# Batch 0's fourth key stack issued directly behind its third, and the last two weights' loads behind the query stacks, in a two-layer cross-attention kernel on eight cores

## The chip, the cores and the metric

The kernel runs on the 8 cores of one Trainium2 chip. Every core runs the same program on its own four of the 32 batches and nothing is exchanged between cores. The metric is the device time in microseconds of the slowest core. Engines are named as in the profile: PE is TensorE, PEld its weight loads, DVE is VectorE, ACT is ScalarE, POOL is GpSimd, SP is SyncE. SPq and POOLq are DMA-issuing instructions on SP and on POOL.

## What is computed

Two cross-attention layers follow each other. Queries are the 112 rows of x, the context has 375 tokens of 512 features, and there are 20 heads of width 16.

```
# layer 0, per batch
text, ip = ctx[:77], ctx[77:]                     # 77 text and 298 image tokens
q = x @ Wq0;  text_out = softmax(q_h k_text_h / 4) v_text_h
text_probs = softmax(q k_text / 4)                # over all heads together
sem = (text_probs @ text) @ ip.T / 4
ip_out = (softmax(q_h k_ip_h / 4 + 0.5 sem) * spatial_mask) v_ip_h
x = (text_out + ip_out) @ Wo0 + b0 + x
# layer 1: the last 8 tokens are the image tokens, with a box mask
q = x @ Wq1;  x = (softmax(q k_text / 4) v_text
                   + softmax(q k_ip / 4 + mask) v_ip) @ Wo1 + b1 + x
```

Float32 operands of the projections and of the scores are split in two parts of a shorter format, hi and lo, and a product is made of three matmuls (hi·hi, hi·lo, lo·hi).

## The kernel before

The whole program is written out as one list of steps, `ORDER` (line 51). A step's name is batch, kind, and indices: `0.ks.0.3` is batch 0, key stack, layer 0, fourth stack. Each engine goes through the list from its start and runs the part of a step that is its own (`step_of_sp`, `step_of_act`, `step_of_dve`, `step_of_pool`, `step_of_pe`). So the list sets the order on every engine, and engines meet only at semaphores. A step that has no part on an engine can move in the list without a change on that engine.

The steps around the change, all in batch 0, layer 0:

- `ks.0.j` on POOL: `stack_k` (L411) copies one quarter of the keys from `k_hi` and `k_lo` into the stacked tile `k_st`, by three DMAs (two of `k_hi`, one of `k_lo`, all issued at L385). Stack j serves the head pairs j, j+4 and j+8. Stacks 2 and 3 have two pairs each and are 94 KB a DMA.
- `qs.0.j` on SP: `stack_q` does the same for the queries into `q_st`, also three DMAs at L385.
- `load.n` on SP: `load_weight(n)` (L436) loads half n of the 16 half weights into one of 7 stage tiles, 320 KB each. For n from 7 up it waits until the half that was in the stage before has been split. Halves 12 and 13 are the weight `k_ip1` (index 6), halves 14 and 15 are `v_ip1` (index 7).
- `weight.w`: ACT rounds the two halves of weight w to `w_hi` (L537) and, for w of 5 and more, POOL subtracts to get `w_lo` (L959).
- `aux.0`, `aux.1` on POOL (L948): two DMAs fill the auxiliary rows of both `k_st` tiles from `aux_in`, which lies in `val`. ACT's first layer-1 values (`v.1.0`), DVE's `ones` and PE's first scores wait for both.
- `max.0.h`: PE multiplies head h's stacked queries by its stacked keys (L1129); DVE takes the row maxima (L805, L806). At heads 0, 2, 4 and 6 PE first waits for key stack and query stack 0, 1, 2 and 3. Head 6 is thus the first that needs `ks.0.3`.
- `v.0.3`, `begin.k.1.0`, `k.1.0`: projections on PE (L1015). `mT.0.0`: PE transposes the first 12 heads' maxima, ACT copies them, and SP stacks them (L408).
- `exp.0.g.c`: scores on PE (L1145), sum with `semT` on DVE (L818), exponential on ACT (L608). `pv.0.g`: probabilities times values on PE (L1168).

In the list before, POOL comes to `ks.0.0`, `ks.0.1`, `ks.0.2`, `weight.5`, `ks.0.3`, `aux.0`, `aux.1`, `weight.6`. SP comes to `qs.0.0`, `load.15`, `qs.0.1`, `load.13`, `qs.0.2`, `qs.0.3`, `load.12`, `load.14`, `mT.0.0`.

Of the kernel before, what the change touches and what calls it, by code (L numbers as in the profile page):

```python
# [72 lines left out]
1.xT.1 2.k.0.0 1.qs.1.0 1.qs.1.1 1.q.1 2.k.0.1 2.k.0.2 2.v.0.0 2.ks.0.0 2.tp.0 1.extra 1.max.1.0 1.max.1.8 2.gram.0
1.max.1.2 2.begin.v.0.1 2.tpn.0 1.max.1.10 2.v.0.1 1.max.1.4 2.tpT.0 1.max.1.6 2.begin.v.0.2 1.max.1.16 1.qs.1.2 2.qs.0.2
2.sem.0 1.max.1.18 1.mT.1.0 2.v.0.2 1.max.1.12 1.max.1.14 2.begin.k.1.0 2.k.1.0 1.mT.1.1 2.max.0.0 2.max.0.1 1.qs.1.3
2.begin.k.1.1 2.qs.0.3 2.max.0.8 2.ks.0.1 2.k.1.1 2.max.0.9 1.exp.1.0.0 2.begin.v.0.3 2.max.0.2 2.v.0.3 2.max.0.3
1.exp.1.0.1 2.max.0.10 2.semT.0 1.exp.1.0.2 2.max.0.11 1.exp.1.1.0 3.next 2.max.0.4 2.max.0.5 2.ks.0.2 1.exp.1.1.1
1.exp.1.1.2 2.ks.0.3 2.max.0.6 1.pv.1.0 1.exp.1.2.0 2.max.0.7 2.max.0.16 1.exp.1.2.1 1.exp.1.2.2 2.max.0.17 1.pv.1.1
2.mT.0.0 1.exp.1.3.0 1.exp.1.3.1 2.max.0.18 2.max.0.19 1.exp.1.3.2 2.max.0.12 1.pv.1.2 2.max.0.13 2.kip 1.exp.1.4.0
1.exp.1.4.1 1.exp.1.4.2 2.max.0.14 2.max.0.15 1.pv.1.3 1.pv.1.4 2.exp.0.0.0 2.mT.0.1 2.exp.0.0.1 1.oT.1.0 2.exp.0.0.2  # L80
2.exp.0.1.0 1.oT.1.1 2.ks.1.0 2.v.1.0 2.exp.0.1.1 2.ks.1.1 2.exp.0.1.2 1.oT.1.2 2.exp.0.2.0 2.ks.1.2 2.exp.0.2.1 2.pv.0.0
3.qs.0.0 2.extra 2.ks.1.3 2.pv.0.1 2.begin.v.1.1 1.hsT.1 2.exp.0.2.2 2.exp.0.3.0 2.exp.0.3.1 2.v.1.1 1.out.1 3.qs.0.1
1.store.1 2.masked 2.exp.0.3.2 2.exp.0.4.0 2.pv.0.2 2.residual.0 2.exp.0.4.1 2.exp.0.4.2 2.v.1.2 2.pv.0.3 3.ctx.0.0 2.qs.1.0
2.pv.0.4 2.oT.0.0 2.oT.0.1 2.oT.0.2 3.q.0 2.qs.1.1 3.ctx.0.1 2.fill.1.303 2.hsT.0 2.qs.1.2 3.ctx.0.2 3.kt.0 2.out.0
2.fill.2.304 2.xT.1 3.k.0.0 2.q.1 3.k.0.1 3.k.0.2 3.v.0.0 2.max.1.0 2.max.1.8 3.gram.0 2.max.1.2 2.max.1.10 3.tp.0 2.max.1.4
3.tpn.0 3.begin.v.0.1 2.max.1.6 2.max.1.16 3.qs.0.2 3.v.0.1 2.max.1.18 2.qs.1.3 2.mT.1.0 3.tpT.0 2.max.1.12 3.sem.0
2.max.1.14 3.begin.k.1.0 2.mT.1.1 3.ks.0.0 3.max.0.0 3.ks.0.1 3.max.0.1 3.max.0.8 3.max.0.9 3.k.1.0 3.max.0.2 3.ks.0.2
3.qs.0.3 3.begin.v.0.2 3.max.0.3 3.max.0.10 3.begin.k.1.1 3.max.0.11 3.semT.0 3.max.0.4 3.max.0.5 3.v.0.2 3.max.0.6
3.max.0.7 3.k.1.1 2.fill.1.305 3.residual.0 3.mT.0.0 3.max.0.16 3.max.0.17 3.max.0.18 3.begin.v.0.3 3.ks.0.3 3.max.0.19
3.max.0.12 3.max.0.13 3.v.0.3 3.exp.0.0.0 3.kip 3.exp.0.0.1 3.max.0.14 3.max.0.15 3.exp.0.0.2 2.fill.10.90 3.mT.0.1 3.ks.1.0  # L90
3.exp.0.1.0 3.exp.0.1.1 3.exp.0.1.2 3.pv.0.0 3.exp.0.2.0 3.exp.0.2.1 3.exp.0.2.2 3.pv.0.1 3.ks.1.1 3.exp.0.3.0 3.exp.0.3.1
3.exp.0.3.2 3.pv.0.2 3.exp.0.4.0 3.exp.0.4.1 3.exp.0.4.2 3.pv.0.3 3.pv.0.4 3.oT.0.0 2.exp.1.0.0 3.oT.0.1 2.exp.1.0.1
3.oT.0.2 3.begin.v.1.0 3.hsT.0 2.exp.1.0.2 3.extra 3.masked 2.exp.1.1.0 3.out.0 3.xT.1 2.fill.1.313 2.exp.1.1.1 3.q.1
3.ks.1.2 3.v.1.0 2.exp.1.1.2 2.pv.1.0 3.ks.1.3 3.begin.v.1.1 3.v.1.1 3.v.1.2 2.exp.1.2.0 3.max.1.0 3.qs.1.0 3.max.1.8
2.pv.1.1 3.max.1.2 3.qs.1.1 3.qs.1.2 3.max.1.10 2.exp.1.2.1 3.max.1.4 2.exp.1.2.2 2.exp.1.3.0 3.max.1.6 2.pv.1.2 3.mT.1.0
2.exp.1.3.1 2.exp.1.3.2 3.max.1.16 3.max.1.18 2.exp.1.4.0 2.exp.1.4.1 2.pv.1.3 2.exp.1.4.2 3.max.1.12 3.max.1.14 3.exp.1.0.0
# [1278 lines left out]
```

How the kernel before makes its waits and increments, by code:

```python
        def stack_q(queue, b, lay, j):  # L388
            queue.wait_ge(q_hi_done[lay], 2 * (b + 1))
            if b == 0 and lay == 1:
                queue.wait_ge(*freed(0, "ipv", 1))
            whole = lambda t: words(t[lay]).rearrange("p k e s -> p k (e s)")
            for third in (0, 2):
                stack(queue, q_st[place_of(b, lay)], q_stacked[lay], whole(q_hi), j, j, third)
            if lay == 0:
                queue.wait_ge(q_lo_done, b + 1)
            else:
                queue.wait_ge(*freed(b, "q", 1))
            stack(queue, q_st[place_of(b, lay)], q_stacked[lay], whole(q_lo), j, j, 1)
# [1 line left out]
        def stack_max(queue, b, lay, half, n):  # L403
            first, end = HALVES[half]
            row = PART * half + n * (end - first)
            queue.wait_ge(*freed(b, "mT", lay, half))
            queue.dma_start(words(q_st[place_of(b, lay)])[ROW_M + n:ROW_M + n + 1, first // 2:end // 2, :].rearrange("a p (r s) -> a (p r) s", r=2),
                            words(max_rows)[row:row + end - first, :]).then_inc(max_stacked[half], 16)
# [21 lines left out]
            def load_weight(n):  # L431
                if n >= STAGES:
                    sp.wait_ge(weight_lo_done, n - STAGES + 1)
                w, h = LOADS[n]
                sp.dma_start(stage[n % STAGES], weights[WEIGHTS[w]][:, h * KH:(h + 1) * KH, :]).then_inc(weight_loaded[n], 16)
# [20 lines left out]
            def stack_k1(b, j):  # L457
                sp.wait_ge(*freed(b, "k", 1, KC - 2))
                sp.wait_ge(ip_k_done, b + 1)
```

## Time and profile before

| | us |
|---|---|
| median of 3 runs | 303.0 (302.76 to 303.43) |
| profiled execution | 306.28 |
| its slowest core (core 2), first to last instruction | 304.5 |
| its other cores | 294.6 to 301.9 |
| PE busy on core 2 | 279.5 (92%) |
| DVE busy | 186.1 (61%) |
| ACT busy | 137.6 (45%) |
| POOL busy | 60.5 (20%) |

The span of a core is the time from its first to its last instruction; 1.8 us of the profiled execution lie outside it (306.28 less 304.5). All times inside an execution are counted from the start of the core's own span. Matmuls are pipelined, so the start of one is a better mark than its end. A wait is told in brackets behind the instruction that it held up, with what ended it.

### The profile page before, as it was taken

The numbers are of one execution on the slowest core, as the hardware profiler recorded it, in microseconds if no ns is written. First come the engines' busy times: TensorE is split into PE (matmuls) and PEld (weight loads), VectorE is DVE, ScalarE is ACT, GpSimd is POOL, SyncE is SP. The second block draws the span as 40 slices with busy tenths as digits, with TensorE's granted clock in tenths as the row PEclk, the third lists the DMA queues.
The fourth block names the chain that finished last, engine by engine and source line by source line (L and its number), as shares of the span: only waits on it lengthen the run. The fifth ranks groups of instructions, "written<-read, shape, count | busy, mean of one in ns | idle before, by whom it ended". The sixth has DMA issues, their size and how long they took to land.

```text
span 304.5 us, 7263 instructions; the slowest of 8 cores (294.6 to 304.5 us)
## 1 busy us (share of the span) xinstructions
PE 279.5 (92%) x2842; PEld 246.5 (81%) x2842; DVE 186.1 (61%) x573; ACT 137.6 (45%) x311; POOL 60.5 (20%) x109
## 2 busy tenths in 40 slices
PE   5499758998899999999999999999999998899997
PEld 3399547967699988988999988898987887686885
DVE  2854525777135978874448787665388986317733
ACT  2364402486242248673422287644312258444760
POOL 0806342600006600000067000000291001040000
PEclk9689976999999999999999999999999999999999
DMA  6986780305926710463267130613573101560001
GB/s 154 306 281 151 203 151 2 128 20 116 264 62 160 205 27 0 102 154 119 62 140 190 25 127 4 154 40 73 123 167 88 37 3 43 108 165 18 5 2 40
DMA packets 22052, 32.10 MB, mean 105 GB/s; under 512 B 5596, under 2 KB 17338, under 8 KB 22011
## 3 DMA queue, kind: packets, MB, share of 16 engines
q1 hardware_dynamic: 17442, 22.66, 28.4%
q0 software_dynamic: 3552, 7.83, 11.3%
q10 hardware_dynamic: 1024, 1.15, 1.3%
q8 instruction: 23, 0.38, 0.6%
q14 instruction: 11, 0.09, 0.1%
HBM read 11.93 MB, written 0.57 MB: 41 GB/s over the span
## 4 chain that ended last, share of the span: by engine, by line
PE 71%; DVE 10%; DMA 6%; ACT 5%; SPq 4%; issue 2%; POOL 1%; DVEq 0%; POOLq 0%
PE ring_banks L1015 42%; PE outputs_pair L1168 8%; PE ring_banks L1145 6%; PE ring_banks L1129 6%; PE ring_banks L1025 4%; DVE row_max L801 4%; SPq L385 3%; ACT prob L608 3%; DMA k_st<-k_lo 2%; DMA ctx_in<-in_ctxT_dram 2%; DVE prob L818 2%; DMA xT_in<-in_xT_dram 2%; PE ring_banks L1276 2%; PE outputs_pair L1129 1%; POOL w_lo L959 1%
## 5 line engine op out<-in xcount | busy, mean ns | idle before, releaser
L1015 PE MATMUL ring_banks<-w_hi,ctx_hi 128*125 128x320 f32 (+1 forms) x128 | 42.5, 332 | 3.9 <-issue 3.9
L1129 PE MATMUL ring_banks<-k_st,q_st 96*112 96x376 f32 (+1 forms) x130 | 39.1, 365 | 7.6 <-DMA k_st<-k_lo 5.1
L1145 PE MATMUL ring_banks<-q_st,k_st 103*125 103x224 f32 x240 | 42.3, 291 | 1.1 <-DVE k_lo L771 0.3
L1015 PE MATMUL ring_banks<-w_lo,ctx_hi 128*125 128x320 f32 (+1 forms) x128 | 40.6, 317 | 0.0
L1015 PE MATMUL ring_banks<-w_hi,ctx_lo 128*125 128x320 f32 (+1 forms) x128 | 40.5, 317 | 0.0
L818 DVE TENSOR_TENSOR prob<-ring_banks,semT 125x448 f32<-125x448 f32 x60 | 34.1, 617 | 9.0 <-PE ring_banks L1145 7.8
L1168 PE MATMUL outputs_pair<-prob,val 125*17 125x112 f32 x1280 | 37.4, 260 | 2.2 <-ACT prob L608 1.9
L1145 PEld LDWEIGHTS ring_banks<-q_st,k_st 103*125 103x125 f32 x240 | 33.3, 188 | 6.6 <-issue 3.5
L608 ACT ACTIVATE prob<-prob 125x448 f32<-125x448 f32 x60 | 32.7, 577 | 11.4 <-DVE prob L818 11.2
L806 DVE CUSTOM_DVE_ANT_0 ring_banks<-ring_banks,sem_f 112x298 f32<-112x298 f32 x80 | 37.3, 466 | 0.0
L1168 PEld LDWEIGHTS outputs_pair<-prob,val 125*17 125x17 f32 x1280 | 28.5, 97 | 8.3 <-ACT prob L608 3.9
L385 POOL DMA_DIRECT2D q_st<-q_hi x16 | 8.9, 557 | 125.9 <-ACT q_hi L528 124.9
L614 ACT ACTIVATE prob<-ring_banks 125x448 f32<-125x448 f32 x60 | 29.4, 545 | 6.0 <-PE ring_banks L1145 5.6
L1129 PEld LDWEIGHTS ring_banks<-k_st,q_st 96*112 96x112 f32 (+1 forms) x130 | 21.4, 182 | 13.2 <-DMA k_st<-k_lo 5.4
L801 DVE TENSOR_REDUCE row_max<-ring_banks 112x2 f32<-112x734 f32 x25 | 22.9, 916 | 11.6 <-PE ring_banks L1129 11.6
L1015 PEld LDWEIGHTS ring_banks<-w_hi,ctx_hi 128*125 128x125 f32 (+1 forms) x128 | 24.0, 187 | 5.7 <-issue 4.6
L805 DVE TENSOR_REDUCE row_max<-ring_banks 112x1 f32<-112x77 f32 x80 | 18.6, 233 | 15.5 <-PE ring_banks L1129 15.3
L1015 PE MATMUL ring_banks<-ctx_hi,w_hi 128*128 128x298 f32 (+2 forms) x80 | 27.8, 348 | 0.0
L1015 PE MATMUL ring_banks<-ctx_lo,w_hi 128*128 128x298 f32 (+2 forms) x80 | 26.6, 332 | 0.0
L1015 PE MATMUL ring_banks<-ctx_hi,w_lo 128*128 128x298 f32 (+2 forms) x80 | 26.4, 330 | 0.0
L563 ACT CAST k_hi<-ring_banks 128x376 fp32r<-128x376 f32 (+1 forms) x20 | 9.4, 470 | 32.9 <-PE ring_banks L1015 19.4
L1015 PEld LDWEIGHTS ring_banks<-w_lo,ctx_hi 128*125 128x125 f32 (+1 forms) x128 | 24.0, 188 | 0.1
(145 smaller groups left out, 493.2 us busy)
## 6 DMA issues: line engine op xcount, KB each, us to landing
ctx_in<-in_ctxT_dram SPq DMA_DIRECT2D x4, 752.0 KB, 4.7
k_st<-k_hi POOLq DMA_DIRECT2D x16, 141.0 KB, 2.9
k_st<-k_hi SPq DMA_DIRECT2D x16, 141.0 KB, 2.6
q_st<-q_hi SPq DMA_DIRECT2D x24, 84.0 KB, 2.3
k_st<-k_hi POOLq DMA_DIRECT2D x16, 94.0 KB, 3.1
k_st<-k_hi SPq DMA_DIRECT2D x16, 94.0 KB, 2.9
q_st<-q_hi SPq DMA_DIRECT2D x24, 56.0 KB, 2.4
wq<-in_Wq_dram SPq DMA_DIRECT2D x2, 576.0 KB, 8.7
```

Source lines behind the costliest of these rows:

```text
L385: queue.dma_start(words(st)[32 * third:32 * third + 32, j:PAIRS:QUADS, :], part[32 * quad:32 * quad + 32, 0:n, :])\
L608: nc.scalar.activation(dst, dst, ACT.Exp).then_inc(prob_done, 1)
L614: nc.scalar.activation(dst, bank(b, "exp", 1, g, c)[0:CT, 0:GROUP_W], ACT.Exp).then_inc(free(b, "exp", 1, g, c), 1)
L801: nc.vector.tensor_reduce(row_max[:, text:text + 2], t[0:S, :, IP1:T], AX_X, ALU.max)
L805: nc.vector.tensor_reduce(row_max[:, text:text + 1], t[0:S, IP0:T], AX_X, ALU.max)
L806: nc.vector.tensor_tensor_reduce(t[0:S, 0:IP0], t[0:S, 0:IP0], sem_f[:, 0:IP0], 1.0, LEAST, ALU.add, ALU.max, row_max[:, image:image + 1]) ...
L818: nc.vector.tensor_tensor(prob[0:CT, n % 2, c * GROUP_W:(c + 1) * GROUP_W].rearrange("p (h s) -> p h s", h=4), bank(b, "exp", 0, g, c)[0:C ...
L1015: last = nc.tensor.matmul(dst, *terms[t], start=(t == 0), stop=(t == n - 1))
L1025: last = nc.tensor.transpose(dst, src, identf[0:n, 0:n])
L1129: last = nc.tensor.matmul(t[0:S, 0:TP], q_st[place][0:rows, p, r * S:r * S + S], k_st[place][0:rows, p, :], start=True, stop=True)
L1145: last = nc.tensor.matmul(t[0:CT, r * PAIR_W:r * PAIR_W + PAIR_W], k_st[place][0:K_EXP, p, c * CT:c * CT + CT], q_st[place][0:K_EXP, p, :] ...
L1168: last = nc.tensor.matmul(pv[n % 2][32 * j:32 * j + PV_W, a * S:a * S + S], val[0:CT, place_of(b, lay), u, h * PV_W:h * PV_W + PV_W], prob ...
```

## The change

Only the list `ORDER` changes. No instruction is added or removed, and no wait; the PSUM banks that the steps get are the same, since none of the moved steps has one. The lines of the list behind the change are only broken at other places.

- `0.ks.0.3` moves from behind `0.max.0.16` to directly behind `0.ks.0.2`, so ahead of `0.weight.5` on POOL.
- `0.aux.0` and `0.aux.1` move with it to directly behind `0.weight.5`. On POOL they still follow both.
- `0.load.15` and `0.load.13` move back on SP, behind `0.qs.0.3`, and `0.load.12` and `0.load.14` follow them at once.

```diff
-0.load.15 0.max.0.1 0.max.0.8 0.ks.0.1 0.max.0.9 0.max.0.2 0.ks.0.2 0.max.0.3 0.weight.5 0.max.0.10 0.begin.k.1.0 0.qs.0.1
-0.max.0.11 0.max.0.4 0.load.13 0.begin.v.0.3 0.max.0.5 0.qs.0.2 0.qs.0.3 0.v.0.3 0.load.12 0.max.0.6 0.load.14 0.max.0.7
-0.max.0.16 0.ks.0.3 0.aux.0 0.aux.1 0.k.1.0 0.mT.0.0 0.weight.6 0.max.0.17 0.begin.k.1.1 0.max.0.18 0.max.0.19 0.max.0.12
+0.max.0.1 0.max.0.8 0.ks.0.1 0.max.0.9 0.max.0.2 0.ks.0.2 0.ks.0.3 0.max.0.3 0.weight.5 0.aux.0 0.aux.1 0.max.0.10
+0.begin.k.1.0 0.qs.0.1 0.max.0.11 0.max.0.4 0.begin.v.0.3 0.max.0.5 0.qs.0.2 0.qs.0.3 0.load.15 0.load.13 0.load.12 0.load.14
+0.v.0.3 0.max.0.6 0.max.0.7 0.max.0.16 0.k.1.0 0.mT.0.0 0.weight.6 0.max.0.17 0.begin.k.1.1 0.max.0.18 0.max.0.19 0.max.0.12
```

## Rows read from the trace of the kernel before

**Rows 1.** Spans and mean granted TensorE clock of the cores.
```profile
core 0: 299.8 us, clock 0.983
core 1: 297.0 us, clock 0.983
core 2: 304.5 us, clock 0.972
core 3: 300.8 us, clock 0.983
core 4: 301.9 us, clock 0.989
core 5: 300.8 us, clock 0.983
core 6: 294.6 us, clock 0.994
core 7: 298.0 us, clock 0.977
```

**Rows 2.** The page, chain that ended last on core 2, share of each engine.
```profile
PE 71%; DVE 10%; DMA 6%; ACT 5%; SPq 4%; issue 2%; POOL 1%; DVEq 0%; POOLq 0%
```

**Rows 3.** Chain of core 2 in order of time: start, us, what.
```profile
39.61 7.48 DMA k_st<-k_lo
```

**Rows 4.** Timeline of PE, core 2: start, us, instruction, idle before and releaser.
```profile
47.14 1.28 PE L1129 MATMUL ring_banks<-k_st,q_st 96*112 96x376 f32 x3 [5.12 <-DMA k_st<-k_lo]
```

**Rows 5.** Waits of PE from 35 to 62 us, cores 0, 1, 3, 4, 5.
```profile
PE ring_banks L1129 <- DMA k_st<-k_lo: 2.2, 1, 2.2
...
PE ring_banks L1129 <- DMA k_st<-k_lo: 0.3, 1, 0.3
...
PE ring_banks L1129 <- DMA k_st<-k_lo: 2.8, 1, 2.8
...
PE ring_banks L1129 <- DMA k_st<-k_lo: 6.1, 1, 6.1
...
PE ring_banks L1129 <- DMA k_st<-k_lo: 3.8, 1, 3.8
```

**Rows 6.** Timeline of PE: two marks on core 7, the second on core 2.
```profile
42.74 0.77 PE L1129 MATMUL ring_banks<-k_st,q_st 96*112 96x376 f32 x3 [0.15 <-DMA k_st<-k_lo]
...
68.02 0.96 PE L1168 MATMUL outputs_pair<-prob,val 125*17 125x112 f32 x32 [1.13 <-ACT prob L608]
...
72.34 0.96 PE L1168 MATMUL outputs_pair<-prob,val 125*17 125x112 f32 x32 [1.13 <-ACT prob L608]
```

**Rows 7.** Timeline of POOL, core 2: weight.5's first subtraction behind ks.0.2.
```profile
35.34 1.54 POOL L959 TENSOR_TENSOR w_lo<-prob,w_hi 128x640 fp32r<-128x640 f32 x1 [6.80 <-ACT w_hi L537]
```

**Rows 8.** Instructions on k_st, core 2: ns min/median/max of an issue, first and last start.
```profile
L385 POOL DMA_DIRECT2D k_st<-k_lo x4: 533/540/557, 24.5 to 39.6; - x4
```

**Rows 9.** DMA issues, core 2 (KB each, us to landing): ks.0.2, aux, load.14.
```profile
k_st<-k_lo POOLq DMA_DIRECT2D x1, 94.0 KB, 4.5
...
k_st<-val POOLq DMA_DIRECT2D x2, 102.8 KB, 6.7
...
prob<-in_w_v_ip_dram SPq DMA_DIRECT2D x1, 320.0 KB, 6.2
```

**Rows 10.** Timeline of ACT, core 2: weight.6 rounded, and the values of v.1.0.
```profile
50.89 1.34 ACT L537 CAST w_hi<-wo 128x640 fp32r<-128x640 f32 x2
...
55.99 0.53 ACT L528 ACTIVATE val<-ring_banks,consts 125x320 f32<-125x320 f32 x1 [0.64 <-PE ring_banks L1015]
```

**Rows 11.** Timeline of SP, core 2: load.15 and load.14.
```profile
27.98 1.93 SPq L436 DMA_DIRECT2D prob<-in_w_v_ip_dram  x1
...
37.78 0.43 SPq L436 DMA_DIRECT2D prob<-in_w_v_ip_dram  x1
```

**Rows 12.** Stretch of core 2: us, busy of PE, PEld, DVE, ACT, POOL, PEclk, DMA, GB/s.
```profile
47.10:51.30 4.20, 4.16 (x14) 3.98 (x15) 2.18 (x10) 0.93 (x3) 0.00 (x0) 0.50 0.00 0
```

**Rows 13.** Timeline of PE, core 2: first product with Wo, for the output of layer 0.
```profile
81.62 1.84 PE L1015 MATMUL ring_banks<-wo,rowT 128*112 128x320 f32 x6 [1.51 <-issue]
```

More of the change, by code:

```diff
@@ L62 @@
 1.q.0 0.xT.1 1.k.0.0 0.q.1 1.k.0.1 1.k.0.2 0.qs.1.2 1.v.0.1 0.max.1.0 0.max.1.8 1.tp.0 1.begin.v.0.2 0.max.1.2 0.max.1.10
-1.tpn.0 1.v.0.2 0.qs.1.3 0.max.1.4 1.gram.0 1.ks.0.0 0.max.1.6 0.max.1.16 1.qs.0.1 1.ks.0.1 1.begin.v.0.3 0.max.1.18
-1.qs.0.2 1.v.0.3 0.max.1.12 1.tpT.0 0.mT.1.0 0.max.1.14 1.sem.0 1.begin.k.1.0 0.mT.1.1 1.max.0.0 1.max.0.1 1.k.1.0 1.max.0.8
+1.tpn.0 1.v.0.2 0.qs.1.3 0.max.1.4 1.gram.0 1.ks.0.0 0.max.1.6 0.max.1.16 1.qs.0.1 1.ks.0.1 1.begin.v.0.3 0.max.1.18 1.qs.0.2
+1.v.0.3 0.max.1.12 1.tpT.0 0.mT.1.0 0.max.1.14 1.sem.0 1.begin.k.1.0 0.mT.1.1 1.max.0.0 1.max.0.1 1.k.1.0 1.max.0.8
 1.begin.k.1.1 1.max.0.9 1.k.1.1 1.max.0.2 0.exp.1.0.0 0.exp.1.0.1 1.max.0.3 0.exp.1.0.2 0.exp.1.1.0 1.max.0.10 1.ks.0.2
@@ L72 @@
 1.residual.0 1.oT.0.2 2.q.0 1.kip 2.next 1.hsT.0 1.v.1.2 2.qs.0.0 2.qs.0.1 2.ctx.0.0 2.ctx.0.1 1.out.0 2.ctx.0.2 2.kt.0
[L73 to L96, printed above, removed]
@@ L97 @@
-2.pv.1.4 3.exp.1.0.1 2.oT.1.0 3.mT.1.1 3.exp.1.0.2 3.exp.1.1.0 3.exp.1.1.1 2.oT.1.1 2.oT.1.2 3.exp.1.1.2 3.pv.1.0
-3.exp.1.2.0 3.exp.1.2.1 3.qs.1.3 3.exp.1.2.2 3.pv.1.1 3.exp.1.3.0 3.exp.1.3.1 3.exp.1.3.2 3.pv.1.2 3.exp.1.4.0 3.exp.1.4.1
-3.exp.1.4.2 2.hsT.1 3.pv.1.3 3.pv.1.4 3.oT.1.0 3.oT.1.1 3.oT.1.2 2.out.1 3.hsT.1 2.store.1 3.store.1 3.out.1 2.fill.7.324
+1.xT.1 2.k.0.0 1.qs.1.0 1.qs.1.1 1.q.1 2.k.0.1 2.k.0.2 2.v.0.0 2.ks.0.0 2.tp.0 1.extra 1.max.1.0 1.max.1.8 2.gram.0 1.max.1.2
+2.begin.v.0.1 2.tpn.0 1.max.1.10 2.v.0.1 1.max.1.4 2.tpT.0 1.max.1.6 2.begin.v.0.2 1.max.1.16 1.qs.1.2 2.qs.0.2 2.sem.0
@@ new lines @@
+1.max.1.18 1.mT.1.0 2.v.0.2 1.max.1.12 1.max.1.14 2.begin.k.1.0 2.k.1.0 1.mT.1.1 2.max.0.0 2.max.0.1 1.qs.1.3 2.begin.k.1.1
+2.qs.0.3 2.max.0.8 2.ks.0.1 2.k.1.1 2.max.0.9 1.exp.1.0.0 2.begin.v.0.3 2.max.0.2 2.v.0.3 2.max.0.3 1.exp.1.0.1 2.max.0.10
+2.semT.0 1.exp.1.0.2 2.max.0.11 1.exp.1.1.0 3.next 2.max.0.4 2.max.0.5 2.ks.0.2 1.exp.1.1.1 1.exp.1.1.2 2.ks.0.3 2.max.0.6
+1.pv.1.0 1.exp.1.2.0 2.max.0.7 2.max.0.16 1.exp.1.2.1 1.exp.1.2.2 2.max.0.17 1.pv.1.1 2.mT.0.0 1.exp.1.3.0 1.exp.1.3.1
+2.max.0.18 2.max.0.19 1.exp.1.3.2 2.max.0.12 1.pv.1.2 2.max.0.13 2.kip 1.exp.1.4.0 1.exp.1.4.1 1.exp.1.4.2 2.max.0.14
@@ new lines @@
+2.max.0.15 1.pv.1.3 1.pv.1.4 2.exp.0.0.0 2.mT.0.1 2.exp.0.0.1 1.oT.1.0 2.exp.0.0.2 2.exp.0.1.0 1.oT.1.1 2.ks.1.0 2.v.1.0
+2.exp.0.1.1 2.ks.1.1 2.exp.0.1.2 1.oT.1.2 2.exp.0.2.0 2.ks.1.2 2.exp.0.2.1 2.pv.0.0 3.qs.0.0 2.extra 2.ks.1.3 2.pv.0.1
+2.begin.v.1.1 1.hsT.1 2.exp.0.2.2 2.exp.0.3.0 2.exp.0.3.1 2.v.1.1 1.out.1 3.qs.0.1 1.store.1 2.masked 2.exp.0.3.2 2.exp.0.4.0
+2.pv.0.2 2.residual.0 2.exp.0.4.1 2.exp.0.4.2 2.v.1.2 2.pv.0.3 3.ctx.0.0 2.qs.1.0 2.pv.0.4 2.oT.0.0 2.oT.0.1 2.oT.0.2 3.q.0
+2.qs.1.1 3.ctx.0.1 2.fill.1.303 2.hsT.0 2.qs.1.2 3.ctx.0.2 3.kt.0 2.out.0 2.fill.2.304 2.xT.1 3.k.0.0 2.q.1 3.k.0.1 3.k.0.2
@@ new lines @@
+3.v.0.0 2.max.1.0 2.max.1.8 3.gram.0 2.max.1.2 2.max.1.10 3.tp.0 2.max.1.4 3.tpn.0 3.begin.v.0.1 2.max.1.6 2.max.1.16
+3.qs.0.2 3.v.0.1 2.max.1.18 2.qs.1.3 2.mT.1.0 3.tpT.0 2.max.1.12 3.sem.0 2.max.1.14 3.begin.k.1.0 2.mT.1.1 3.ks.0.0 3.max.0.0
+3.ks.0.1 3.max.0.1 3.max.0.8 3.max.0.9 3.k.1.0 3.max.0.2 3.ks.0.2 3.qs.0.3 3.begin.v.0.2 3.max.0.3 3.max.0.10 3.begin.k.1.1
+3.max.0.11 3.semT.0 3.max.0.4 3.max.0.5 3.v.0.2 3.max.0.6 3.max.0.7 3.k.1.1 2.fill.1.305 3.residual.0 3.mT.0.0 3.max.0.16
+3.max.0.17 3.max.0.18 3.begin.v.0.3 3.ks.0.3 3.max.0.19 3.max.0.12 3.max.0.13 3.v.0.3 3.exp.0.0.0 3.kip 3.exp.0.0.1
@@ new lines @@
+3.max.0.14 3.max.0.15 3.exp.0.0.2 2.fill.10.90 3.mT.0.1 3.ks.1.0 3.exp.0.1.0 3.exp.0.1.1 3.exp.0.1.2 3.pv.0.0 3.exp.0.2.0
+3.exp.0.2.1 3.exp.0.2.2 3.pv.0.1 3.ks.1.1 3.exp.0.3.0 3.exp.0.3.1 3.exp.0.3.2 3.pv.0.2 3.exp.0.4.0 3.exp.0.4.1 3.exp.0.4.2
+3.pv.0.3 3.pv.0.4 3.oT.0.0 2.exp.1.0.0 3.oT.0.1 2.exp.1.0.1 3.oT.0.2 3.begin.v.1.0 3.hsT.0 2.exp.1.0.2 3.extra 3.masked
+2.exp.1.1.0 3.out.0 3.xT.1 2.fill.1.313 2.exp.1.1.1 3.q.1 3.ks.1.2 3.v.1.0 2.exp.1.1.2 2.pv.1.0 3.ks.1.3 3.begin.v.1.1
+3.v.1.1 3.v.1.2 2.exp.1.2.0 3.max.1.0 3.qs.1.0 3.max.1.8 2.pv.1.1 3.max.1.2 3.qs.1.1 3.qs.1.2 3.max.1.10 2.exp.1.2.1
@@ new lines @@
+3.max.1.4 2.exp.1.2.2 2.exp.1.3.0 3.max.1.6 2.pv.1.2 3.mT.1.0 2.exp.1.3.1 2.exp.1.3.2 3.max.1.16 3.max.1.18 2.exp.1.4.0
+2.exp.1.4.1 2.pv.1.3 2.exp.1.4.2 3.max.1.12 3.max.1.14 3.exp.1.0.0 2.pv.1.4 3.exp.1.0.1 2.oT.1.0 3.mT.1.1 3.exp.1.0.2
+3.exp.1.1.0 3.exp.1.1.1 2.oT.1.1 2.oT.1.2 3.exp.1.1.2 3.pv.1.0 3.exp.1.2.0 3.exp.1.2.1 3.qs.1.3 3.exp.1.2.2 3.pv.1.1
+3.exp.1.3.0 3.exp.1.3.1 3.exp.1.3.2 3.pv.1.2 3.exp.1.4.0 3.exp.1.4.1 3.exp.1.4.2 2.hsT.1 3.pv.1.3 3.pv.1.4 3.oT.1.0 3.oT.1.1
+3.oT.1.2 2.out.1 3.hsT.1 2.store.1 3.store.1 3.out.1 2.fill.7.324
```

## The prediction

> **What bounds the kernel now.** I read the list of cores first. The slowest core needs 304.5 us, the fastest 294.6 us, with the same program and nearly the same granted clock [rows 1]. So something costs the cores different amounts, and that is where a small reordering can matter. The page's chain says what kind of kernel this is: PE is 71% of it and transfers only 6% [rows 2]. A microsecond saved on a transfer counts only where PE stands still for it. The chain in order of time shows the place: on core 2 one DMA of the fourth key stack runs from 39.61 us for 7.48 us [rows 3], and PE waits 5.12 us for it before head 6, at 47.14 us [rows 4]. This is the only PE wait over 2 us that the chain has behind the start-up. The same wait is 2.2, 0.3, 2.8, 6.1 and 3.8 us on cores 0, 1, 3, 4 and 5 [rows 5], and 0.15 us on core 7 [rows 6]; core 6 is the fastest core and can be left aside. It is uneven because it is a transfer's landing.
>
> Is that wait what separates the cores? I subtract it from each span. Core 0: 299.8 - 2.2 = 297.6. Core 1: 296.7. Core 2: 304.5 - 5.1 = 299.4. Core 3: 300.8 - 2.8 = 298.0. Core 4: 295.8. Core 5: 297.0. Core 7: 298.0 - 0.15 = 297.85. The slowest falls from 304.5 to 299.4, the next are at 298.0 and 297.85 [rows 1, 4 to 6]. Most of the slow end of the list is this one wait, though not all the spread.
>
> **The fourth key stack on POOL.** Before, its three DMAs are queued behind both subtractions of weight 5, and POOL can't start these until ACT has rounded the weight: POOL is idle for 6.80 us ahead of 35.34 us, so the third stack's issue ended at 35.34 - 6.80 = 28.54 us [rows 7]. Moved, the fourth stack is issued from 28.54 us on; its third DMA, which before began to travel at 39.61 us, follows two issues of 0.54 us [rows 8] behind the first, at about 28.54 + 1.1 = 29.6 us, 10 us earlier. The third stack's last DMA took 4.5 us to land [rows 9], the slow one 7.48 us [rows 3]. So the stack is complete between 34.1 and 37.1 us, against the moment at which PE stands ready for head 6, 47.14 - 5.12 = 42.02 us. At least 4.9 us of slack remain. **Term: -5.1 us on core 2**, the whole wait, and the wait of each other core on that core. Issuing takes POOL 3 x 0.54 = 1.6 us [rows 8], inside its 6.80 us of idle time: cost nothing. Were that cover gone, weight 5's low part would be late by up to 1.6 us, and its reader is the projection v.1.0 on PE, whose result ACT takes at 55.99 us [rows 10].
>
> **The auxiliary rows.** They still stand behind weight 5 and are issued about 1.6 us earlier, since the stack is no longer ahead of them. They took 6.7 us [rows 9]: behind weight 5's two subtractions of 1.54 us (35.34 + 3.1 = 38.4 us) and two issues they land near 38.4 + 1.2 + 6.7 = 46.3 us. ACT is held by them at v.1.0, 55.99 us before [rows 10] and 55.99 - 5.1 = 50.9 us after. Slack 4.6 us; cost nothing.
>
> **The loads on SP.** Before, load 15 sits ahead of the second query stack, where its issue takes 1.93 us [rows 11], and load 13 ahead of the third. Moved back, query stacks 1 to 3 are issued 1.93 us earlier or a little more. On core 2 PE didn't wait for them by the chain, so that gives nothing there; on other cores it may give a few tenths. The four loads then come together. Three query stacks stand ahead of all of them, so the last can't come much before 37.78 - 1.93 = 35.9 us, and not after 37.78 us, since the same issues lie ahead of it [rows 11]. Load 14 took 6.2 us to land [rows 9]. The nearest bound for four in a row is four loads' bytes against those two: at worst each queues behind the others and the last takes twice as long, 12.4 us, landing at 35.9 + 12.4 = 48.3 us; at best 6.2 us, 42.1 us. The first reader is ACT's weight 6 (loads 12 and 13) at 50.89 us [rows 10], after the change 45.8 us. Between the ends I take the best side, because load 12 is third of four and because the key stack and its 3 x 94 KB no longer ride with them. Cost 0, with 0 and 48.3 - 45.8 = 2.5 us as bounds, the 2.5 only if load 12 lands as late as the last. Nothing else stands behind the loads on SP than mT.0.0's stacking, which needs PE's work first. Load 15's wait for its stage is long satisfied by then.
>
> **Sharing the engines.** The moved stack puts 3 x 94 KB into the stretch in which query stack 1 travels, and load 15's 320 KB [rows 9] leave it: 38 KB less. I count zero, with ends of -1.93 us (all of load 15's issue time, on a core that waits for the query stack) and +1.6 us (a stack's issue time on top). The Trainium skill, page "DMA: Bandwidth & Descriptors", section "Issuing engines are not separate DMA queues", says that transfers from different issuers run on the same 16 engines and interleave, which speaks against this edit: the stack isn't free because POOL issues it. By it the query stack would come later by the stack's share, were load 15 not gone from there; by the bytes, the sum stays as it is.
>
> **The sum.** Everything behind head 6 hangs on PE, and no fixed date lies behind the last weights' loads: later transfers are issued when compute has reached a point, so they move along. Core 2: 304.5 - 5.1 = 299.4 us; slowest core then still core 2; with 1.8 us outside the span this execution would give 301.2 us instead of 306.28. The median before is 303.0, 3.3 us under the profiled execution. If that difference lay in a smaller wait, only 5.1 - 3.3 = 1.8 us would be gained (301.2); if it lay elsewhere, 5.1 us (297.9). Between these ends I go by the cores that show no such luck: 298.0 and 297.85 us, core 3 and core 7, are the floor, plus 1.8 outside gives 299.7. I forecast **299.5 us**, 1.2% less.
>
> **Rivals.** (B) *The clock gives something back too.* After the wait PE ran at half clock, 1.2 GHz, for the 4.2 us from 47.1 to 51.3 us on core 2 [rows 12]; at 2.4 GHz that work is about 2.1 us. The gain would be 2.1 us more and the time 299.5 - 2.1 = 297.4. Against it: from head 6 to the first full group of probabilities times values, core 7, with almost no wait, took 68.02 - 42.74 = 25.28 us and core 2 took 72.34 - 47.14 = 25.20 us [rows 4, 6]. The low clock seems to fall elsewhere rather than vanish (mean clock 0.977 and 0.972 [rows 1]). In the same sense "TensorE: Matmul & The Clock Gate" of the Trainium skill, section "Why this matters for your kernels", tells to avoid PE-idle gaps between bursts because the clock drops after them; core 2's row fits that, the comparison with core 7 does not show the saving. Chance 0.12.
>
> (C) *A new wait takes over part of the old one*: the bunched loads land late and ACT stands at weight 6, or the auxiliary rows hold v.1.0. Price up to 2.5 us of the gain: 299.5 + 2.5 = 302.0. Chance 0.10.
>
> (D) *It does nothing for the time.* In ordinary executions the slowest core may be one like core 7, whose wait is 0.15 us. Then 303.0 stays. Against it: such a core stands at 298.0 + 1.8 = 299.8 here. Chance 0.08.
>
> (E) *Slower.* The waits spread the cores by 10 us, and so their bulk loads. Without them all cores ask for the same weights in closer phase. Wo is such a load: its first reader stood 1.51 us on core 2 [rows 13]. If the slowest core gains 0.15 us and newly pays 1.51 us, the time is 304.4. It decides where the slowest core's key-stack wait is under 1.5 us. Chance 0.08.
>
> **The chances.** The forecast has 0.62, at 298.2 to 301.0 by itself. Faster by over 0.2% are the forecast, B and C: 0.84. D is within 0.2%, about what a measurement of this kernel can tell from no change: 0.08. E is slower: 0.08. The range reaches from a little under B to C and leaves out D and E and thin tails: 296.8 to 302.2.
>
> **What would show it.** Right: PE's bracket ahead of head 6 is gone or under 0.3 us on all eight cores, POOL issues four key stacks in a row ending near 30 us, and from head 6 on each core still needs about 25 us to the first probabilities times values. The spread of the spans shrinks. A wait of ACT at weight 6 or of DVE at L735 would show C; a granted clock of 1.00 throughout 37 to 62 us on most cores B; longer brackets at Wo or at the batch-1 inputs E. The prediction would be wrong above all if the unprofiled runs owe their 303.0 us to a core without the wait.

## The result and the profile after

| | before | with the change |
|---|---|---|
| median, first comparison | 303.2 us | 299.3 us (298.55 to 300.86) |
| profiled execution | 306.28 us | 300.86 us |
| its slowest core | 304.5 us (core 2) | 299.1 us (core 3) |

The ratio is 0.9875, 95% interval 0.9832 to 0.9918: faster by 1.2%. The same kernel was compared again on three later occasions, below: 0.993 (0.9895 to 0.9965), 0.9948 (0.9905 to 0.9991) and 0.9922 (0.9884 to 0.996). So the change is faster each time, by 0.5 to 1.25%. These ratios are over the fast runs alone, and a run counts as slow from 1.5% above the fastest of its kernel: where one run of before was unusually short (298.87 and 300.23 us), 18 and 5 ordinary runs of before at the usual granted clocks fall out with the slow ones, and over the medians of all runs the four gains are 1.3, 0.9, 1.2 and 1.3%.

The spans and granted clocks of the cores after, against [rows 1]:

```profile
core 0: 294.1 us, clock 0.988
core 1: 295.5 us, clock 0.988
core 2: 295.6 us, clock 0.986
core 3: 299.1 us, clock 0.986
core 4: 296.6 us, clock 0.988
core 5: 296.9 us, clock 0.989
core 6: 297.2 us, clock 0.983
core 7: 295.7 us, clock 0.994
```

The spread has halved here, from 9.9 to 5.0 us; over the ordinary runs of the later comparisons it falls less, from about 7.7 us to about 6.3 us in the mean. The rows of PE at head 6 and at the first full group of probabilities times values, core 2 after; they answer to [rows 4, 6]. There is no bracket at head 6 any more:

```profile
40.75 0.68 PE L1129 MATMUL ring_banks<-k_st,q_st 96*112 96x376 f32 x3
...
64.73 0.96 PE L1168 MATMUL outputs_pair<-prob,val 125*17 125x112 f32 x32 [1.13 <-ACT prob L608]
```

Head 6 has no wait on any of the eight cores. POOL on core 2 after, in order of time: the fourth stack is the last pair of L385 rows, ahead of weight 5, and the auxiliary rows follow weight 5 (against [rows 7]):

```profile
28.41 1.06 POOL L385 DMA_DIRECT2D k_st<-k_hi  x2
29.47 0.54 POOL L385 DMA_DIRECT2D k_st<-k_lo  x1
34.25 1.54 POOL L959 TENSOR_TENSOR w_lo<-prob,w_hi 128x640 fp32r<-128x640 f32 x1 [4.24 <-ACT w_hi L537]
35.93 1.55 POOL L959 TENSOR_TENSOR w_lo<-wo,w_hi 128x640 fp32r<-128x640 f32 x1
37.42 1.24 POOL L948 DMA_DIRECT2D k_st<-val  x2
```

SP on core 2 after: query stack 1, then the four loads (against [rows 11]):

```profile
26.89 3.38 SPq L385 DMA_DIRECT2D q_st<-q_hi  x2
30.31 1.64 SPq L385 DMA_DIRECT2D q_st<-q_lo  x1
...
36.14 0.58 SPq L436 DMA_DIRECT2D prob<-in_w_v_ip_dram  x1
36.77 0.90 SPq L436 DMA_DIRECT2D wo<-in_w_k_ip_dram  x2
37.72 0.43 SPq L436 DMA_DIRECT2D prob<-in_w_v_ip_dram  x1
```

The last load is issued at 37.72 us, as before at 37.78. What was new is on ACT. The timeline of ACT on core 4 after (against [rows 10]), then DVE's wait for ACT's copy of PE's layer-1 keys, and PE's wait for DVE's maxima:

```profile
45.55 1.35 ACT L537 CAST w_hi<-wo 128x640 fp32r<-128x640 f32 x2 [2.43 <-DMA wo<-in_w_k_ip_dram]
...
48.44 1.35 ACT L537 CAST w_hi<-prob 128x640 fp32r<-128x640 f32 x2 [1.17 <-DMA prob<-in_w_v_ip_dram]
```

```profile
47.31 0.54 DVE L771 TENSOR_TENSOR k_lo<-ring_banks,k_hi 128x368 fp32r<-128x368 f32 x1 [1.52 <-ACT k_hi L563]
49.55 0.29 PE L1025 MATMUL ring_banks<-consts,row_max 112*66 112x112 f32 x1 [0.74 <-DVE row_max L806]
```

ACT waited for no load before. Now it waits for the loads of weight 6, by 0.64, 1.22, 2.43, 2.63 and 2.54 us on cores 0, 2, 4, 5 and 7. It takes PE's layer-1 keys late for that, DVE's maxima are queued behind them, and PE stands 0.74, 0.95 and 0.86 us on cores 4, 5 and 7 ahead of the second transpose of the maxima.

**Where the time went.** I cut each core's span at two marks, head 6 (the first L1129 row behind `v.0.3`) and the first full group of probabilities times values (L1168 with 1.13 us ahead of it). Means over the eight cores of one profiled execution, in us:

| profiled execution | wait at head 6 | start to head 6 | head 6 to group | group to end | span |
|---|---|---|---|---|---|
| before | 2.72 | 43.88 | 25.46 | 230.34 | 299.68 |
| change, first | 0 | 40.71 | 24.47 | 231.16 | 296.34 |
| change, second | 0 | 40.88 | 24.39 | 230.94 | 296.21 |
| change, third | 0 | 40.65 | 24.63 | 229.90 | 295.18 |
| change, fourth | 0 | 40.87 | 24.41 | 230.47 | 295.76 |

Three microseconds are gained up to head 6, one more behind it, and the long rest is the same within the changes of one execution to the next. The execution of before is 2.3 us over its usual time of some 304, so its mean wait is probably on the high side. The means of all cores' spans over the runs behind the three later ratios fall less: 298.44 to 296.61, 297.10 to 295.30, 297.71 to 295.95, each time by 1.8 us.

The microsecond behind head 6 is mostly a matter of the clock. Before, the granted clock from 44 to 51 us was 0.76, 0.53, 0.52, 0.51 and 0.56 on cores 0, 2, 3, 4 and 5, the five that had waited 2.2 us or more, and 1.00 on cores 1, 6 and 7, which had waited 0.30, 1.31 and 0.15 us. But on cores 0, 1 and 7 it was low later, in the scores from 57 to 64 us (0.79, 0.76 and 0.76). Two stretches of core 7 before, columns as in [rows 12]:

```profile
44.00:51.00 7.00, 6.98 (x44) 6.36 (x43) 6.45 (x33) 4.10 (x8) 4.70 (x3) 1.00 0.50 141
57.00:64.00 7.00, 6.55 (x84) 4.88 (x83) 4.84 (x10) 5.14 (x12) 0.00 (x0) 0.76 0.04 13
```

From head 6 to the group the five cores took 25.2 to 26.5 us, cores 1 and 7 took 25.4 and 25.3 us, and core 6, at 1.00 throughout, 23.80 us.

### The profile page after: what moved, and what is told of

It reads as the page before. It is cut to its first block, busy times and chain, and to the rows that moved or that the text cites. A ratio compares the mean times of both kernels' runs of the same rounds, so it can differ in the third digit from the quotient of the medians.

```text
span 299.1 us, 7263 instructions; the slowest of 8 cores (294.1 to 299.1 us)
## 1 busy us (share of the span) xinstructions
PE 278.6 (93%) x2842; PEld 244.1 (82%) x2842; DVE 186.5 (62%) x573; ACT 137.9 (46%) x311; POOL 60.5 (20%) x109
## 4 chain that ended last, share of the span: by engine, by line
PE 68%; DVE 12%; DMA 10%; SPq 5%; ACT 4%; issue 2%; POOL 0%; DVEq 0%; POOLq 0%
PE ring_banks L1015 37%; PE outputs_pair L1168 8%; PE ring_banks L1145 7%; PE ring_banks L1129 7%; PE ring_banks L1025 4%; SPq L385 4%; DVE row_max L801 4%; DMA prob<-in_w_v_ip_dram 4%; DMA wq<-in_Wq_dram 3%; DVE prob L818 2%; ACT prob L608 2%; DMA xT_in<-in_xT_dram 2%; DMA ctx_in<-in_ctxT_dram 2%; PE ring_banks L1276 2%; PE outputs_pair L1129 1%
## 5 line engine op out<-in xcount | busy, mean ns | idle before, releaser
L1015 PE MATMUL ring_banks<-w_hi,ctx_hi 128*125 128x320 f32 (+1 forms) x128 | 41.8, 326 | 2.9 <-issue 1.6
L1145 PE MATMUL ring_banks<-q_st,k_st 103*125 103x224 f32 x240 | 43.0, 295 | 0.9 <-DVE k_lo L771 0.3
L1129 PE MATMUL ring_banks<-k_st,q_st 96*112 96x376 f32 (+1 forms) x130 | 38.2, 356 | 2.7 <-DVE row_max L806 0.9
L1168 PE MATMUL outputs_pair<-prob,val 125*17 125x112 f32 x1280 | 38.4, 265 | 2.2 <-ACT prob L608 1.9
L1015 PE MATMUL ring_banks<-w_lo,ctx_hi 128*125 128x320 f32 (+1 forms) x128 | 39.9, 312 | 0.0
L1015 PE MATMUL ring_banks<-w_hi,ctx_lo 128*125 128x320 f32 (+1 forms) x128 | 39.8, 311 | 0.0
L1168 PEld LDWEIGHTS outputs_pair<-prob,val 125*17 125x17 f32 x1280 | 29.2, 99 | 8.6 <-ACT prob L608 3.9
L385 POOL DMA_DIRECT2D q_st<-q_hi x16 | 8.9, 556 | 125.2 <-ACT q_hi L528 124.2
L1129 PEld LDWEIGHTS ring_banks<-k_st,q_st 96*112 96x112 f32 (+1 forms) x130 | 21.0, 178 | 8.0 <-issue 2.7
L1015 PE MATMUL ring_banks<-ctx_hi,w_hi 128*128 128x298 f32 (+2 forms) x80 | 27.0, 338 | 0.4 <-DVE w_lo L723 0.4
L1015 PE MATMUL ring_banks<-ctx_lo,w_hi 128*128 128x298 f32 (+2 forms) x80 | 25.7, 321 | 0.0
L1015 PEld LDWEIGHTS ring_banks<-w_hi,ctx_lo 128*125 128x125 f32 (+1 forms) x128 | 23.4, 183 | 0.0
```

The costliest lines, as they stand in the source:

```text
L385: queue.dma_start(words(st)[32 * third:32 * third + 32, j:PAIRS:QUADS, :], part[32 * quad:32 * quad + 32, 0:n, :])\
L1015: last = nc.tensor.matmul(dst, *terms[t], start=(t == 0), stop=(t == n - 1))
L1129: last = nc.tensor.matmul(t[0:S, 0:TP], q_st[place][0:rows, p, r * S:r * S + S], k_st[place][0:rows, p, :], start=True, stop=True)
L1145: last = nc.tensor.matmul(t[0:CT, r * PAIR_W:r * PAIR_W + PAIR_W], k_st[place][0:K_EXP, p, c * CT:c * CT + CT], q_st[place][0:K_EXP, p, :] ...
L1168: last = nc.tensor.matmul(pv[n % 2][32 * j:32 * j + PV_W, a * S:a * S + S], val[0:CT, place_of(b, lay), u, h * PV_W:h * PV_W + PV_W], prob ...
```

## Experiments

Line numbers in kernels whose list or code was edited lie 3 to 9 above those of the kernel before. "Landing" is the time from the issue of the fourth stack's last DMA to its landing.

**Each part alone.** The list of before with the one move (steps between are left out at "..."):

```diff
-0.ks.0.2 0.max.0.3 0.weight.5 0.max.0.10 ... 0.max.0.16 0.ks.0.3 0.aux.0 0.aux.1
+0.ks.0.2 0.ks.0.3 0.max.0.3 0.weight.5 0.max.0.10 ... 0.max.0.16 0.aux.0 0.aux.1
```

> Only the fourth key stack moves ahead of weight 5 on POOL (POOL's order is that of the change); the loads stay where they were on SP. Theory (the late key stack is the cost): the wait ahead of head 6 is under 0.3 us on all cores, and the time is that of the change, 299.3 us, within 0.8 us; the stack still shares the engines with load 15, so PE's wait ahead of head 2 for query stack 1 stays at 0.3 to 1.7 us on some cores. Rival (the loads are what mattered): the time stays near 303 us.

Measured: 301.3 us, ratio 0.9898 (0.9861 to 0.9935). That is 2 us above what I expected, but before took 304.12 us beside it. Head 6 has no wait on seven cores and 0.55 us on one, for which the profile names no transfer. The stack's move alone gives all of the gain that can be told from noise. But query stack 1 is still behind load 15, and PE waits for it ahead of head 2 on all eight cores, 0.4 to 2.4 us, mean 1.3 us, against a mean of 0.75 us before: a stack more shares the engines with it. Timeline of PE, core 7 of this kernel:

```profile
37.58 0.74 PE L1132 MATMUL ring_banks<-k_st,q_st 96*112 96x376 f32 x3 [2.37 <-DMA q_st<-q_lo]
```

The other part alone:

```diff
-0.max.0.0 0.load.15 ... 0.max.0.4 0.load.13 ... 0.qs.0.3 0.v.0.3 0.load.12 0.max.0.6 0.load.14
+0.max.0.0 ... 0.max.0.4 ... 0.qs.0.3 0.load.15 0.load.13 0.load.12 0.load.14 0.v.0.3 0.max.0.6
```

> Only the four loads move behind the query stacks; the fourth key stack stays behind weight 5. Theory: the wait ahead of head 6 stays, 0 to 6 us by core, perhaps 1 us longer, since the four loads are then in flight together with the stack; time 302.5 to 305 us. Rival (the loads are what mattered): near 299.5 us and the wait gone.

Measured: 306.94 us, ratio 1.0118 (1.0064 to 1.0172), slower, and by more than I expected. The waits of PE from 30 to 62 us on core 5, and the DMA issues around the stack's last on core 2 (KB each, us to landing):

```profile
PE ring_banks L1132 <- DMA k_st<-k_lo: 8.6, 1, 8.6
```

```profile
k_st<-k_lo POOLq DMA_DIRECT2D x1, 94.0 KB, 8.6
```

The wait is there on all eight cores, 2.9 to 8.6 us, mean 5.5 against 2.7 before. With four loads in flight instead of two the stack lands later still.

**The whole change on the same occasion.** No edit to it.

> The whole change once more, beside its two parts on one chip. Theory: 299.3 us within 0.8 us, no wait of over 0.3 us ahead of head 6 on any core, and on some cores ACT waits for a weight half at weight 6 or 7 (1.2 and 1.0 us on core 2 of the first profile) with PE then waiting up to 1 us ahead of the second transpose of the maxima.

Measured: 301.42 us, ratio 0.993 (0.9895 to 0.9965), again 2 us above the time that I expected, beside the same 304.12 us. No wait at head 6. The interval overlaps that of the stack's move alone, so what the loads' move adds to it can't be told from nothing. It shortens the wait for query stack 1 (over 0.6 us on two cores instead of six) and brings waits of ACT for weight halves (0.9 to 3.3 us on five cores at either weight; with the stack alone 0.2 to 1.7 us on three).

**What makes the stack slow.** Two kernels with the stack left where it was, one execution of each. First, loads 12 and 14 taken out of its flight:

```diff
-0.v.0.3 0.load.12 0.max.0.6 0.load.14 0.max.0.7 0.max.0.16 0.ks.0.3 0.aux.0 0.aux.1 0.k.1.0 0.mT.0.0
+0.v.0.3 0.max.0.6 0.max.0.7 0.max.0.16 0.ks.0.3 0.aux.0 0.aux.1 0.k.1.0 0.mT.0.0 0.load.12 0.load.14
```

> The kernel before, with loads 12 and 14 issued only behind the first maxima's stacking, so that they are not in flight when the fourth key stack travels. Theory (the stack is slow because it shares the engines with 640 KB of loads): its last DMA lands in 3 to 5 us instead of 7.5 us, and PE's wait ahead of head 6 falls to 0 to 2 us on all cores; ACT then waits 4 to 6 us for load 12 at weight 6. Rival (the auxiliary rows behind it are the cause): the landing stays at 6 to 8 us.

Then the auxiliary rows taken out of it instead:

```diff
-0.ks.0.3 0.aux.0 0.aux.1 0.k.1.0 0.mT.0.0 0.weight.6
+0.ks.0.3 0.k.1.0 0.mT.0.0 0.weight.6 0.aux.0 0.aux.1
```

> The kernel before, with the two auxiliary-row DMAs issued behind weight 6 on POOL, so that they are not in flight when the fourth key stack travels. Theory (the two loads slow the stack): the landing of its last DMA stays at 5 to 8 us. Rival (the auxiliary rows slow it): it lands in 3 to 5 us and PE's wait ahead of head 6 is under 2 us on all cores.

The DMA issues around the stack's last on core 2, the first kernel and then the second; [rows 3] has 7.48 us:

```profile
k_st<-k_lo POOLq DMA_DIRECT2D x1, 94.0 KB, 2.0
```

```profile
k_st<-k_lo POOLq DMA_DIRECT2D x1, 94.0 KB, 2.4
```

All eight cores of each kernel, landing in us:

| kernel | least | mean | most | mean wait at head 6 |
|---|---|---|---|---|
| before | 2.5 | 5.2 | 7.5 | 2.7 |
| loads alone moved | 5.2 | 7.4 | 9.4 | 5.5 |
| auxiliary rows out of flight | 2.4 | 3.4 | 4.3 | 1.0 |
| loads 12 and 14 out of flight | 2.0 | 2.05 | 2.1 | 0.1 |
| the change (stack at 28 us) | 4.3 | 4.8 | 5.3 | 0 |
| stack alone moved | 5.5 | 6.0 | 6.7 | 0.1 |

Both of my alternatives hold a part. Without the loads the landing is the same 2.0 to 2.1 us on every core, with the auxiliary rows still right behind the stack, and faster than the 3 to 5 us that I expected: the loads are the main cause, and without them there is no spread. Without the auxiliary rows it is 3.4 instead of 5.2 us in the mean, where I had expected 5 to 8 us from the loads alone: so beside the loads the rows add to it. Neither kernel is faster: one execution each gave 303.76 and 307.64 us beside 303.98 us for before. Where the loads come late, ACT stands for them; ACT on core 2 of the first kernel, and on core 2 of the second, where it waits for the auxiliary rows:

```profile
49.48 1.35 ACT L540 CAST w_hi<-wo 128x640 fp32r<-128x640 f32 x2 [5.39 <-DMA wo<-in_w_k_ip_dram]
```

```profile
53.55 0.53 ACT L531 ACTIVATE val<-ring_banks,consts 125x320 f32<-125x320 f32 x1 [6.46 <-DMA k_st<-val]
```

So the loads can't go behind the stack without ACT paying for it; the stack can go ahead of them.

**The clock.** In the kernel before, PE's wait is filled with small matmuls into head 6's own bank:

```diff
+                if (b, lay, h) == (0, 0, 6):
+                    t = claim(b, "max", lay, h)
+                    for n in range(40):
+                        nc.tensor.matmul(t[:, 0:P], identf, identf, start=True, stop=True)
                 if p < QUADS and r == 0:
```

> The kernel before, with 40 small matmuls on PE ahead of its wait for the fourth key stack, written into head 6's own bank (5 us of work at 2.4 GHz, 10 us at 1.2 GHz). The result is the same; only the wait is filled. Theory B (the half clock after the wait is caused by it): granted clock 1.00 from head 6 to 62 us on most cores, and from head 6 to the first full group of probabilities times values (25.2 to 26.5 us before on seven cores) 23.7 to 24.2 us. Rival (the low clock comes anyway): 25 us or more. The time itself is about that of before or up to 5 us longer, since cores with a short wait now do 5 us of idle work.

Measured: 307.4 us in one execution. The fill was larger than I had written, 8.8 us on core 2 (42.05 to 50.90 us) and not 5: the trace has 80 matmuls for the 40 written.

```profile
42.05 9.09 PE L1116 MATMUL ring_banks<-consts 128*128 128x128 f32 x80
```

So all cores come to head 6 late (49.21 us in the mean). But from head 6 to the group they take 23.74, 23.75, 23.74, 23.75, 23.77, 23.74, 23.74 and 23.74 us, against 23.8 to 26.5 before. The stretches of core 2 of this kernel (columns as in [rows 12], where the same work ran at 0.50):

```profile
42.00:47.00 5.00, 5.00 (x47) 5.00 (x46) 0.00 (x0) 0.53 (x1) 0.00 (x0) 1.00 0.48 41
47.00:51.00 4.00, 4.00 (x39) 4.00 (x38) 0.00 (x0) 0.00 (x0) 0.00 (x0) 1.00 0.00 0
51.00:62.00 11.00, 10.97 (x71) 10.25 (x70) 9.51 (x46) 5.23 (x12) 6.29 (x4) 1.00 0.25 87
```

So the low clock behind head 6 cost 1.7 us in the mean before (25.46 - 23.75), and 2.1 us on the five cores that had waited 2.2 us or more (their mean is 25.85 us). That part of the price was not in my sum. The fill doesn't say that the wait is the only cause: it also took away the low stretch in the scores, which cores 1 and 7 had almost without a wait. What brings that one on is open.

**The loads' order.** The change, but with both halves of weight 6 first:

```diff
-0.load.15 0.load.13 0.load.12 0.load.14
+0.load.13 0.load.12 0.load.14 0.load.15
```

> The whole change, but the four loads come in the order 13, 12, 14, 15, so that both halves of weight 6 are asked for first. If ACT's wait at weight 6 comes from load 15 being ahead of it, that wait is gone, PE's wait of 0.7 to 1.0 us ahead of the second transpose of the maxima goes with it on the cores that had it, and the time is 0 to 0.8 us under that of the change. Rival (the engines are shared whatever the order, and the last of four loads ends at the same time): the wait moves to weight 7 and the time stays within 0.3 us.

Measured: 301.0 us, ratio 0.9882 (0.9839 to 0.9926) beside 0.993 for the change; the intervals overlap. ACT's wait at weight 6 is gone on seven cores and 0.17 us on one; at weight 7 one core waits 1.89 us. PE's wait at the second transpose is gone everywhere. The cause of ACT's wait is shown, a gain in time is not. From head 6 to the group the cores took 24.47 us in the mean, as in the first profile of the change: four of them have the low clock of the scores instead and take 25.2 to 25.3 us.

**Filling early.** Even without a wait at head 6 the clock falls earlier, where PE is paced by DVE's maxima. The stretches of core 2 with the change:

```profile
35.00:42.00 7.00, 6.84 (x32) 6.49 (x32) 4.99 (x28) 0.53 (x1) 3.52 (x4) 0.76 0.69 176
42.00:62.00 20.00, 19.44 (x197) 16.25 (x196) 16.27 (x56) 12.90 (x29) 6.31 (x4) 0.96 0.38 81
```

Two kernels fill it, one on the change and one with weight 6 first too. The change itself was timed beside them.

```diff
+                if (b, lay) == (0, 0) and h in (9, 2, 3, 10):
+                    for n in range(5 if h == 9 else 3):
+                        nc.tensor.matmul(pv[1][:, 0:P], identf, identf, start=True, stop=True)
                 t = claim(b, "max", lay, h)
...
+                    if b == 0:
+                        for n in range(3):
+                            nc.tensor.matmul(pv[1][:, 0:P], identf, identf, start=True, stop=True)
                     evacuated(b, "sem", 0)
```

> The change once more, as the base for the two filled kernels on this chip. Expected: 1.0 to 1.25% under the kernel before, half clock (1.2 GHz) on every core for 3 us or more between 35 and 42 us.

> The change, with 17 small matmuls on PE, written into an unused PSUM bank in the stretch where PE is paced by DVE's row maxima (ahead of the transposes of sem and of heads 9, 2, 3 and 10). Theory (thin work on PE ahead of head 6 makes the clock fall): the granted clock from 35 to 62 us is 1.00 on most cores, head 6 comes up to 1.7 us earlier, and the time is 1 to 2 us under that of the change. Rival (the clock falls later instead, or the fills delay the maxima): the time is within 0.6 us of the change.

> The same fills, and the loads in the order 13, 12, 14, 15. Theory: as fills_early, with ACT's wait at weight 6 also gone; 0 to 0.8 us under fills_early. It would then beat both kernels.

Measured, in this order: 299.99 us, ratio 0.9948 (0.9905 to 0.9991); 300.77 us, 0.9965 (0.9885 to 1.0044); 298.81 us, 0.993 (0.9882 to 0.9979). The change itself has low clock between 35 and 42 us on six of its cores here and not on all. The fills alone show nothing, and head 6 did not come up to 1.7 us earlier: 40.55 us in the mean against 40.65 in the change beside it. With weight 6 first as well, the median is 1.2 us under the change. Whether that is real was asked again on another occasion, with the change beside it:

> The change as a base for the next kernel on the same chip: 0.5 to 1.25% under the kernel before.

> Early fills and the loads in the order 13, 12, 14, 15, a second time. If its lead of 1.2 us over the change in the medians (298.81 against 299.99 us) is real, it is 0.5 to 1.5 us under the change here too. Rival (that lead was chance): within 0.4 us of it or above.

Measured: the change 300.59 us, ratio 0.9922 (0.9884 to 0.996); with fills and weight 6 first 298.38 us, ratio 0.9855 (0.9796 to 0.9914). Its lead is 2.2 us in the medians, 1.2 us the first time, so it came again, larger than the 0.5 to 1.5 us that I expected: of its 6 runs the slowest, 299.77 us, is above only one of the change's 13. It beats both kernels. In the means of all cores' spans the lead is 0.4 us the first time and 1.2 us the second. Neither of its two parts showed a gain over the change by itself, so how the gain divides between them is open. The stretches of core 2, this kernel's last profile:

```profile
35.00:42.00 7.00, 7.00 (x46) 6.72 (x45) 5.76 (x27) 1.88 (x5) 2.01 (x4) 1.00 0.89 210
42.00:62.00 20.00, 18.72 (x223) 15.53 (x221) 15.81 (x52) 13.14 (x30) 6.74 (x6) 1.00 0.23 65
```

From head 6 to the group seven of eight cores take 23.64 to 23.73 us in that profile. The fills were again larger than meant (in the kernel with the filled wait 40 such matmuls took 8.8 us, 0.22 us each), so they probably delay the maxima too. A smaller fill was not tried.

## Why the prediction held, and which of its steps did not

The forecast was 299.5 us and the measured median 299.3 us. The main step held: the wait was the cost, and it went. That the number fits to 0.2 us is partly luck, since two steps failed and two effects that I had left out, a gain and a cost, stand against each other. Point by point:

- **The wait and its end.** Right. PE's bracket at head 6 is gone on all cores, and POOL issues four key stacks in a row, ending at 30.0 us on core 2. The stack's last DMA took 4.7 us there, at the short end of the 4.5 to 7.48 us that I had set, so the stack was complete at 34.2 us and PE came to head 6 at 40.75 us.
- **The auxiliary rows.** Their cost was nothing, as I had said, but the slack was thin. On core 2 they took 8.8 and 9.8 us to land and not 6.7, so the last landed near 48 us, and ACT took the values of v.1.0 at 48.42 us and not at 50.9. On one core of the change's second profile ACT waited 0.20 us for them.
- **The slowest core.** The subtraction of the waits gave 299.4 us as the slowest and a floor at 298.0; the profile has 299.1. The number is close, the core isn't the same: core 3 came to head 6 at 40.26 us, early, and lost time later. It took 25.40 us to the group, at a low clock, and then waited 1.10 us at Wo, 0.95 us at layer 1's Wq and 1.23 us at the third batch's queries. The first of these waits in the timeline of PE:

```profile
74.54 1.84 PE L1015 MATMUL ring_banks<-wo,rowT 128*112 128x320 f32 x6 [1.10 <-issue]
```

- **The loads, taken at no cost.** This step failed, and it is rival C's mechanism that came. I put the bounds at 0 and 2.5 us and took the lower. Measured: 0.6 to 2.6 us of waiting on ACT on five cores, 0.7 to 1.0 us of it on PE on three, which is 0.3 us in the mean, far under C's price of 2.5 us. On core 2 load 12 landed near 44.3 us, between my two ends for the last load of 42.1 and 48.3 us; but ACT stood ready at 44.38 - 1.22 = 43.2 us and not at 45.8. I had reasoned that load 12 is third of four and lands early; the kernel with weight 6 first shows that the place in the order decides it.
- **Query stacks 1.93 us earlier.** Failed as well. Before, SP issued load 15 and query stack 1 on core 2 in 1.93 + 1.72 + 0.65 = 4.3 us; after, it needed 3.38 + 1.64 = 5.0 us for query stack 1 alone. The last issue of query stack 3 ended 0.7 us earlier, while that core had come to query stack 0 1.0 us earlier anyway. The last load is issued at 37.72 us, the late end of what I allowed. I had taken the issue time for load 15's own; without the load, the next transfer was held up for as long.
- **The clock, rival B.** I set aside the 2.1 us because core 7, almost without a wait, took as long behind head 6 as core 2. That comparison misled: core 7 lost the time in another place, in the scores from 57 to 64 us, and core 2 right behind its wait. With the wait filled, all cores take 23.7 us, so 2.1 us was about right for a core that had waited. My sign that each core would still need about 25 us fails on half of the cores of the change (23.7 to 24.0 us on four, 24.9 to 25.4 on the others). The gain is 1.0 us in the mean, after PE's new waits of 0.3 us in the mean. The gain left out in B and the cost left out at the loads pull the sum in opposite directions, which is part of why it came out.
- **The size in ordinary runs.** I placed the gain at 3.5 us between 1.8 and 5.1. The ratios of the four comparisons gave 1.2, 0.7, 0.5 and 0.8%, thus 3.8 down to 1.6 us, and the medians of all runs 3.9, 2.7, 3.6 and 3.9 us. So the order of the gain is right. Where it would lie between the bounds I had taken from cores 3 and 7 of a single execution; that this came out to 0.2 us is luck.
- **Rivals D and E.** D fell: the time moved. For E the rest of the span was 0.8 us longer in the first profile of the change, and I would have taken it for E. The next three had 230.94, 229.90 and 230.47 us against 230.34 before. Nothing is shown of a lasting cost of cores in closer phase.
- **Engines shared between issuers.** I had this at zero by the bytes. For the change it holds: PE's wait for query stack 1 falls from a mean of 0.75 us to 0.1 to 0.3 us in its four profiles. It holds only because load 15 left too; the stack alone raised that wait to 1.3 us. The other side, that the loads' move alone would hurt a stack left behind, was not in the prediction, and at +1.2% it is as large as the gain of the change. By "DMA: Bandwidth & Descriptors" of the Trainium skill, section "Issuing engines are not separate DMA queues", transfers from POOL and SP interleave on the same engines; the landings of 2.0, 5.2 and 7.4 us with none, two and four loads alongside agree.

## What to carry to other kernels

Where cores run the same program and differ by several microseconds, subtract each core's longest wait from its span first: if the spans come together, the wait is the thing to move. Issue small transfers that someone needs soon ahead of large ones that are needed late, over all queues together, and count what a moved large load will now travel beside. A wait of PE can cost its length and then some clock; price it by a run in which the wait is filled with work, not by comparison with another core, which may lose its clock elsewhere.
